# Summing the sixteen state contributions through accumulating transposes instead of identity matmuls

### Which function is being tuned?

```python
D, N = 256, 16                                   # channels, states
A_disc = jnp.exp(delta[..., None] * A)           # (B, T, D, N)
B_x = delta[..., None] * Bm[:, :, None, :] * x1[..., None]
def step(hc, inp):
    a, b = inp
    hc = a * hc + b
    return (hc, hc)
_, hs = jax.lax.scan(step, h0, (Ad_t, Bx_t))
y = jnp.einsum('tbdn,btn->btd', hs, Cm)          # the sum over the states
y = jax.nn.silu(g) * y                           # the gate
out = y @ out_W + out_b
```

### Which lines change?

The identity matmuls that sum the states are replaced by transposes that accumulate in `ps_y`: now the weighted states are the stationary operand and the identity moves, so `ps_y` holds the sum with tokens on the partitions. For each pair of states there are eight such transposes of 128x128. At the end ScalarE copies the bank to SBUF (`ysumT`, which lies in the memory of `u`), four transposes bring it back into `ps_y`, and only then comes the gate; `u` of the next sequence is written after those four. The strings in `ORDER` are laid anew for all engines. ScalarE's gains 8 steps `o`, TensorE's goes from 8 to 16 steps `o` and from 203 to 191 steps `w`. The strings are cut here.

```diff
--- before.py
+++ after.py
@@ -38,43 +38,43 @@
 ORDER = {
...
     "pe": """
-        wwwwpffccpffwwwwccppfwccfwwccpwccmccmccmmccmccmmcccwwccccccccccccccccccscwccwcccccscccsscNccscww
-        wwnsnpnsppsspopccffcpccwclclccflfwclpwwlwwwlfccfcwccwwwwwwmccmmcmccmccmmccwccwwcccccwccccccwwscc
...
-        swwwsssowwlwwwlllllwwwwwwwwwww
+        wccccccwwccccNcccccccccccwnpwnwncwcccwppfwfccwffwwcwwwppwcpfcccfcwwwwwwcccpmccmmcmccmccmmccccccw
+        ccwcccccccccccccccccsccccssccNcccccsnspsnnppsspsopcofcpfccclccfclflcclpwllfccfccwcmccmmwcmcmccmm
...
+        Ncsccccccscnsnnssssoowfwfwfflwlwwwwllwwwwwlffwwwwwwlmmmmwmwwmmwwwwwwsswwwwwwwwswwwwwwwswwswswwsw
+        swsoowwwwwwwwlwwlllwwllwww
     """,
 }
@@ -213,6 +213,7 @@
         bcrow = sb("bcrow", [P, RING, 2, 2, T])
         delta = sb("delta", [P, NC, T])
         u = sb("u", [P, NC, T])
+        ysumT = u[:].rearrange("p c t -> p (c t)").rearrange("p (t n) -> p t n", t=TT)
         zero = sb("zero", [P, NC, 2])
         zero_bf = sb("zero_bf", [P, P], BF16)
 
@@ -299,6 +300,7 @@
         bc_w, bc_r = sem("bc_w"), [sem(f"bc_r{i}") for i in range(RING)]
         ad_ps, bx_sb, hs_sb, y_ps = (sem(n) for n in ("ad_ps", "bx_sb", "hs_sb", "y_ps"))
         hc_dve, hc_pool = sem("hc_dve"), sem("hc_pool")
+        ysumT_sb, yT_ps = sem("ysumT_sb"), sem("yT_ps")
         yg_sb, mo_ps, x3_sb = sem("yg_sb"), sem("mo_ps"), sem("x3_sb")
         x2_sb, x2b_sb, x3b_sb = sem("x2_sb"), sem("x2b_sb"), sem("x3b_sb")
         lr_ps, lr_sb, lr_r, lo_ps, weff = (sem(n) for n in ("lr_ps", "lr_sb", "lr_r", "lo_ps", "weff"))
@@ -733,6 +735,11 @@
                             last = A(adisc[:, c, n, 1:T], delta[:, c, 1:T], ACT.Exp, scale=amat[:, c, 2 * j + n:2 * j + n + 1])
                         last.then_inc(ad_ps, 1)
 
+            def mamba_out(b):
+                yield
+                act.wait_ge(y_ps, b * 8 + 8)
+                A(ysumT, ps_y[:].rearrange("p (t n) -> p t n", t=TT), ACT.Copy).then_inc(ysumT_sb, 1)
+
             def lora_ffn(b):
                 yield
                 act.wait_ge(lr_ps, b + 1)
@@ -745,7 +752,7 @@
                     last.then_inc(h1_sb, 1)
                 exp_ln_tables()
 
-            run("act", x=(setup, (0,)), p=prep, c=core, n=norm, f=ffn, m=mamba, s=scan, l=lora_ffn)
+            run("act", x=(setup, (0,)), p=prep, c=core, n=norm, f=ffn, m=mamba, s=scan, o=mamba_out, l=lora_ffn)
 
 
         @block.vector
@@ -949,6 +956,8 @@
                     dve.wait_ge(delta_sb, b * 2 + c + 1)
                     if c == 0:
                         dve.wait_ge(xc_sb, b * 2 + 2)
+                        if not is_first(b):
+                            dve.wait_ge(yT_ps, b)
                     V.tensor_tensor(u[:, c], delta[:, c], xc[:, c], ALU.mult).then_inc(u_sb, 1)
 
             def scan(b):
@@ -974,7 +983,7 @@
 
             def mamba_out(b):
                 yield
-                dve.wait_ge(y_ps, b * 8 + 8)
+                dve.wait_ge(yT_ps, b + 1)
                 V.tensor_tensor(y[:], ps_y[:].rearrange("p (c t) -> p c t", c=NC), gsilu[:], ALU.mult).then_inc(yg_sb, 1)
                 yield
                 dve.wait_ge(mo_ps, b + 1)
@@ -1009,7 +1018,7 @@
                 return nc.tensor.transpose(o, i, ident[0:n, 0:n])
 
 
-            summing, scanned = [False], [0]
+            summing, scanned, opened = [False], [0], [0]
             pe.wait_ge(zero_set, 1)
             for _ in range(WARM_UP):
                 mm(ps_y[:], zero_bf[:], zero_bf[:].unsqueeze(1).to_broadcast([P, 4, P]))
@@ -1276,13 +1285,12 @@
                         if j == 0 and not is_first(b):
                             pe.wait_ge(yg_sb, b)
                         summing[0] = j < N // 2 - 1 or c < NC - 1
-                        for n in range(2):
-                            if j < N // 2 - 1:
-                                last = mm(ps_y[:].rearrange("p (c t) -> p c t", c=NC), ident[:], hs[:, j % HB, :, n],
-                                          start=(j == 0 and n == 0), stop=False)
-                            else:
-                                last = mm(ps_y[:, c * T:(c + 1) * T], ident[:], hs[:, j % HB, c, n], start=False,
-                                          stop=(c == NC - 1 and n == 1))
+                        for k in (range(NC) if j < N // 2 - 1 else (c,)):
+                            for n in range(2):
+                                for t in range(TT):
+                                    last = nc.tensor.matmul(
+                                        ps_y[:, t * DI + k * P:t * DI + (k + 1) * P], hs[:, j % HB, k, n, t * P:(t + 1) * P], ident[:],
+                                        is_transpose=True, start=(j == 0 and k == 0 and n == 0 and t == 0), stop=not summing[0] and n == 1 and t == TT - 1)
                     last.then_inc(y_ps, 1)
                 scanned[0] += 1
 
@@ -1294,11 +1302,20 @@
 
             def warm(_):
                 yield
-                if scanned[0] and not summing[0]:
+                if scanned[0] > opened[0] and not summing[0]:
+                    pe.wait_ge(ysumT_sb, scanned[0])
+                elif scanned[0] and not summing[0]:
                     pe.wait_ge(yg_sb, scanned[0])
                 zero_step()
 
             def mamba_out(b):
+                yield
+                pe.wait_ge(ysumT_sb, b + 1)
+                for c in range(NC):
+                    for t in range(TT):
+                        last = tr(ps_y[:, c * T + t * P:c * T + (t + 1) * P], ysumT[:, t, c * P:(c + 1) * P])
+                last.then_inc(yT_ps, 1)
+                opened[0] += 1
                 yield
                 pe.wait_ge(yg_sb, b + 1)
                 if b < BATCH - 1:
```

More of the change, by code:

```diff
@@ L40 @@
     "sp": """
-        pppppppcccppccpppcccrrprcrcrrrrppprppplpcclcrrrrrccrrrrppplpccrrrrpccrcrrlrrpppplpcpppccrrrrrrcc
-        rrrpppllcccpprrrrrccrrrpprppllcccrrrcrcpprrprprrppllcccrrrrcrcrrrrllrrrlrrrrrrll
+        ppppppcccppccppppcccrrrrccrrrppprrppplcccrrrrlccrrrrppprpppplcccrrrrcpcrrrrrppppllcprpcrrrrcccrr
+        rrpppllpcpppccrrrcrrpcrrrrpppllpccclrrrrrccrrrrppppllcccrrrrrccrrrrllrrrrrrrrrll
     """,
     "pool": """
-        xppppcppppccnppffpmpcuuuuuuuuuuuuuuuucnoplpplffpmcuuuuuuuuuuuuuuuucnolppplffpuuuuuuuuuuuuucmuucu
@@ L46 @@
-        nolppffppmuuuuuuuuuuuuuuuucclnolppffpplmuuuuuuuuuuuuuuuccunolpplffpcpmuuuuuuuuuuuuuuuunolcffcuuu
-        uuuuuuuuuuuumunollfflmuuuuuuuuuuuuuuuuoll
+        xppppcpppcpcnppffppcmuuuuuuuuuuuuuuucunopplpffclmpuuuuuuuuuuuuuuuucnolppplffcmuuuuuuuuuuuupuuuun
+        oclppffpmpluuuuuuuuuuuuuuuucncolppffppuuuuuuuuuuuuuuluccumnolppffplpuuuuuuuuuuuuuuucucmnollffuuu
+        uuuuuuuuuuucuumnolfflmuuuuuuuuuuuuuuuuoll
     """,
     "act": """
-        ppppppppppppxpppcxpxppccccccccccccccccccccccccccnpppffppppfcmpmmmpmmscccscccccscccscccssccccscss
@@ L51 @@
[L51 to L55, removed]
+        pppppppppppcppppxpxxppcccccccccccccccccccccccccccnpppffppppfpmmmpmmmccccssccccsscccsccccsscccsss
@@ L56 @@
+        cccscsccccssssncppppofpflpplpfmmmmpmmsscccccsccccscccssccccccsscscsccccsssccsssnppoppcplffpplpfm
+        mmmmmssccccccsscccsscccsscccpssccccccssccccsscssnoppppflfplppcfpmmpmmmmsscccscccccsssccscccssscc
+        ccccsccsscccsccssppnopppplffplcfmpmmpmmmssccccscccssccsccccccsscscsccccscscccssccssnppopfpflpplp
+        fpmmmpmmmscccsccccsccssccsccccssccsscscccscssccccssnolfflfcmmmmmmsscccccscccsscccscccccssscccsss
+        ccccsscccssnoffllfmmmmmmssssssssssssssssoll
     """,
     "dve": """
-        ppxxpxxxpccccccccccccccccccccccccccxxNxnnccnfffffccccpfffffccpccfccfcmcccccccmcccccmcmssssssssss
@@ L59 @@
[L59 to L63, removed]
@@ L64 @@
-        sssssssNsnsssnsnsfffoffoolfllffffffmllmmmsssssssssssssssssssssssssooollll
+        ppxxxxxxppcccccccccxcccxccccccccccccccNnnccnfffffccccpfffffcccpcfccfcccmcccccmcccccmcmssssssssss
+        ssssNssssssnssnsssnfffoffoccocccccplcplffffflccccxfcfcmccccclmccccccmmcsssssssssssssssssNsssnsss
+        ssnnoffofffoccccclpclpfffffcclccfccfmcccccccmcccccmmccssssssssssssNssssssssnssnsssnfffoffcolcocl
+        cclfffffpplfccfccmcccccccmccccccmcccmcsssssssssssssssssssNssnssssnccoonfolffffcclcccclpffffflpcc
@@ L65 @@
+        fccfmcccccccmccccccmmcsssssssssssssssssNsssnssnsssnffofffolccccocflcclffffpccplfccfcmcccclcccmcc
+        ccccmmcsssssssssssssssssssNsssnsssnonfoccofcfffclcclfffffcclccfccfmcccclcccmccccccmmcsssssssssss
+        sssssssNssnssnssnsffofffooflflfffffmllmmmsssssssssssssssssssssssssooollll
     """,
     "pe": """
-        ppppwwpppwppwwpxpppxccccccccccccxccccccwwcwpccccccccccccccccccccccccccccccccccccccNwcwwnncpnpccc
-        wwwwpffccpffwwwwccppfwccfwwccpwccmccmccmmccmccmmcccwwccccccccccccccccccscwccwcccccscccsscNccscww
@@ L74 @@
-        npnpswscspcowfpfcccffcllwwcwlpcwlwwwwlwcwflfccwwwcpwwwcmccmmccmccmccmwccmccccccccccccwwccccccccc
-        ssccwcscccNcccccscsccsnsnnssocclcwwcflflccfflwwwwwllccfwccfcwcwcwwwwmccmmccmccmccmwccmwccwwwwccc
```

(13 more changed lines are left out.)

### Where does the old version spend its time?

How to read it: one execution, slowest core, us unless ns; L and a number is a source line. 1 busy time by engine, 2 the same in 40 slices (tenths; PEclk the granted TensorE clock), 3 DMA queues, 4 the chain that set the end, 5 groups by cost and what they waited for, 6 DMA issues and landing times.

```text
span 794.7 us, 12170 instructions
## 1 busy us (share of the span) xinstructions
PE 689.8 (87%) x4422; PEld 415.3 (52%) x4422; DVE 612.7 (77%) x1083; ACT 410.1 (52%) x832; POOL 387.3 (49%) x475
## 2 busy tenths in 40 slices
PE   5558968999999899998999899999897999869677
PEld 2225536556654665555546565466454665446224
DVE  1268177999879897998798778998799579973692
ACT  1213533964478447834685348735682439533542
POOL 6532123774368534933495337834573017612571
PEclk6677999999999999999999899999899699988899
DMA  5331300560144103411443004510452005000410
GB/s 138 67 120 50 115 13 9 163 195 25 29 136 143 59 33 117 153 68 61 128 134 136 1 22 137 192 41 2 126 174 90 0 11 181 34 8 1 153 66 8
DMA packets 41241, 66.40 MB, mean 84 GB/s; under 512 B 8041, under 2 KB 30398, under 8 KB 38846
## 3 DMA queue, kind: packets, MB, share of 16 engines
q1 hardware_dynamic: 39006, 64.58, 25.2%
q10 hardware_dynamic: 2176, 1.05, 0.5%
HBM read 57.68 MB, written 7.86 MB: 82 GB/s over the span
## 4 chain that ended last, share of the span: by engine, by line
PE 46%; DVE 30%; issue 12%; ACT 6%; POOL 4%; DMA 1%; SPq 1%; DVEq 0%; ACTq 0%; POOLq 0%
PE ps_s L1005 11%; PE ps_f L1005 11%; PE ps_y L1005 10%; DVE shared L963 10%; PE ps_n L1005 7%; PE ps_v L1005 4%; DVE mx L865 4%; POOL shared L586 3%; ACT probs L670 2%; PE ps_f L1009 1%; DVE bn L783 1%; ACT ps_f L733 1%; DVE x L794 1%; DVE rec L888 1%; DVE shared L972 1%
## 5 line engine op out<-in xcount | busy, mean ns | idle before, releaser
L586 POOL TENSOR_TENSOR shared<-u,bcrow 128x512 f32<-128x512 f32 x128 | 200.1, 1593 | 64.1 <-DMA bcrow<-bc_dram 52.0
L963 DVE TENSOR_TENSOR_SCAN shared<-ps_f,shared 128x512 f32<-128x512 f32 x128 | 151.0, 1207 | 12.0 <-ACT ps_f L733 6.5
L865 DVE TENSOR_REDUCE mx<-ps_s 128x2 f32<-128x512 f32 (+1 forms) x192 | 125.7, 685 | 40.5 <-PE ps_s L1005 38.9
L1005 PE MATMUL ps_s<-stack_mem 72*128 72x128 bf16 (+3 forms) x1024 | 142.7, 257 | 6.9 <-DVE mx L865 5.5
L1005 PE MATMUL ps_y<-shared,ident 128*128 128x512 f32 (+1 forms) x288 | 124.9, 564 | 11.3 <-DVE shared L972 10.5
L733 ACT ACTIVATE ps_f<-delta,amat 128x255 f32<-128x255 f32 x256 | 109.8, 473 | 32.5 <-DVE shared L963 31.7
L1005 PEld LDWEIGHTS ps_s<-stack_mem 74*128 74x128 bf16 (+1 forms) x1024 | 83.3, 102 | 62.5 <-issue 17.6
L1005 PE MATMUL ps_y<-zero_bf 128*128 128x512 bf16 x419 | 112.8, 398 | 1.1 <-DVE zero_bf L806 1.1
L670 ACT ACTIVATE probs<-ps_s 128x512 f32<-128x512 f32 x192 | 103.5, 594 | 19.2 <-PE ps_s L1005 18.8
L972 DVE TENSOR_TENSOR shared<-shared,bcrow 128x1024 f32<-128x1024 f32 x56 | 82.3, 1470 | 1.6
L1005 PEld LDWEIGHTS ps_y<-shared,ident 128*128 128x128 f32 x288 | 51.3, 194 | 52.5 <-issue 32.4
(11 more groups left out here) (213 smaller groups left out, 1061.2 us busy)
## 6 DMA issues: line engine op xcount, KB each, us to landing
bcrow<-bc_dram SPq DMA_DIRECT2D x64, 512.0 KB, 4.2
stack_mem<-stack_dram SPq DMA_DIRECT2D x96, 192.0 KB
stack_dram<-parts SPq DMA_DIRECT2D x24, 256.0 KB, 4.1
x_tm<-in_L_attn_x_dram ACTq DMA_DIRECT2D x8, 128.0 KB, 2.8
xb<-in_L_attn_x_dram SPq DMA_DIRECT2D x8, 128.0 KB, 2.2
out_dram<-y_out SPq DMA_DIRECT2D x8, 128.0 KB, 2.1
fmem<-in_L_attn_conv_w_dram SPq DMA_DIRECT2D x1, 512.0 KB
lmem<-in_L_ffn_W_dram SPq DMA_DIRECT2D x2, 256.0 KB
```

The costliest lines, as they stand in the source:

```text
L586: G.tensor_tensor(bx[:, j % 2, c], u[:, c].unsqueeze(1).to_broadcast([P, 2, T]), bcrow[:, j % RING, 0], ALU.mult).then_inc(bx_sb, 1)
L865: V.tensor_reduce(mx[:, a, min(i, 1), hd[0]:hd[-1] + 1:2], ps_s[:, n % 2].rearrange("p (h n) -> p h n", h=len(hd)), AX.X, ALU.max).then_in ...
L963: V.tensor_tensor_scan(hs[:, j % HB, c].rearrange("p n t -> p (n t)"), ps_f[:, c, :], bx[:, j % 2, c].rearrange("p n t -> p (n t)"), 0.0, ...
L1005: return nc.tensor.matmul(o, lhsT, rhs, start=start, stop=stop, **kw)
```

### How fast was the old version?

| | before |
|---|---|
| median time of 3 runs | 803.4 us (797.03 to 807.55) |
| the profiled execution: its time / its span | 796.39 us / 794.7 us |
| TensorE busy | 689.8 us (87%), 4422 matmuls |
| VectorE busy | 612.7 us (77%) |
| ScalarE busy | 410.1 us (52%) |
| GpSimd busy | 387.3 us (49%) |
| mean granted TensorE clock | 0.931 |
| chain of waits, by engine | PE 46%, DVE 30%, issue 12%, ACT 6%, POOL 4% |

### What was predicted before the run?

The prediction took TensorE and VectorE to bound the kernel together where the change acts. From 803 us it took 24 us for shorter sums and added 6 us for the return path: about 785 us, range 771 to 803.

### Faster or slower?

Change in run time: +2.2%.

The change made the kernel slower: 811.49 us median of 20 runs (803.75 to 826.84) against 795.66 us median of 20 runs before (784.43 to 807.55), ratio 1.0218, 95% interval 1.0187 to 1.0249. The ratio leaves disturbed executions out, so it isn't exactly that of the medians. That the kernel is slower is clear of the noise; whether it is by more than 2% is not.

A forecast was written before the change was run, and what follows sets the result against it.

The forecast's parts named there:

- What bounds the kernel: In the scan beside the next attention: TensorE (1.72 us of sums per pair) and VectorE (3.69 us) bound the kernel together.
- The cost of a pair: TensorE's sum of two states: eight pipelined transposes at 0.9 to 1.0 us instead of four matmul records at 1.72 us.
- The gain that reaches the end: After the last scans and in attention stretches, where TensorE leads: 3 to 4 us saved per sequence, together about 24 us.
- The return path: Copy, four transposes and two handovers: about 1.5 us per sequence, bare in the last, partly covered elsewhere, about 6 us together.
- strongest way to the other side: VectorE's pace everywhere, bare return in all eight sequences, new order's waits: about 820 us; slower by over 2% given 0.08.
- Its first part: In the rival for about 820 us: VectorE's pace holds everywhere, so nothing of TensorE's freed time arrives.
- The base: Whole kernel before the change: the starting time of 803 us from which the forecast's gain and cost were counted.

### Why was the prediction wrong?

The main cause of the measured outcome, 2.2% slower, is that the shortened sums leave TensorE idle in the new order and its granted clock falls to the lower level more often: between 95 and 790 us it is 0.93, where the same order with the old sums has 0.98 and takes 797.56 us, 1.0004 times before. Old-style sums cut to half, with no transposes and no way back, lose 1.8% in this order. Matmuls of zeros in the freed time lift the clock to 0.97 and bring the loss from 2.2% to 1.1%, and from 1.6% to 0.4% where the return path (the copy and the transposes back) is left out as well. The return path is the smaller part: leaving it out alone took the ratio from 1.0218 to 1.0163, about 0.5%.

Point by point:

- **What bounds the kernel.** The prediction said that TensorE and VectorE bound the scans together. In the last sequence, with no attention beside it, VectorE does it alone: with half the sum, in the old order, the pairs still come every 3.51 us. Beside the attention both had a part: the fourth sequence's scans fell from 34.2 to 31.5 us, but the third's grew from 35.2 to 36.6 us, and the eight stages together take 267.6 us, against 268.0 us before.
- **The cost of a pair.** Forecast 0.9 to 1.0 us for eight transposes instead of 1.72 us; measured 0.87 us, a little better.
- **The gain that reaches the end (the step that failed).** Forecast "3 to 4 us per sequence where TensorE leads", 24 us together. Halving the sum in the old order, with nothing added, took 1.0043 times before (0.9981 to 1.0105): nothing is left of it at the end. Between the profiles of before and after, the eight scan stages went from 268.0 to 265.4 us. Two things stand in its place. TensorE led the chain of waits there, with 1.72 us for each pair, but VectorE stood right behind it at 3.69 us per pair, and the prediction counted a gain although it had named that. And the halved sums ran at a clock of 0.902 to 0.910 instead of 0.917 to 0.948; by the spread of single executions (about 4 us per 0.01) they gained some 6 us, an estimate, which the lower clock took back.
- **The clock.** The prediction had no term for it, and this is the larger omission. Between 95 and 790 us it went from 0.96 to 0.93, and in the new order, which has 0.98 with the old sums, this fall makes the bulk of the loss. A place to see it: in the first sequence TensorE waits 2.96 us with the transposes and 2.92 us with half the old sum, not 1.44 us, before the same step, and the next matmuls take 1.22 us in both instead of 0.71 us.
- **The return path.** Forecast 1.5 us per sequence, 6 us in all. The way is 1.4 us long in the trace, and leaving it out gave about 0.5%, 4 us, though the two intervals overlap (1.0187 to 1.0249 with it, 1.0096 to 1.0229 without); from the last scan to the gate the traces have 29.6 us with it and 25.8 us without. Right in size, as far as the noise lets one say.
- **The order.** The prediction's strongest way to the other side was VectorE's pace, the return path bare everywhere and waits of the new order, for 820 us. Its first part held in the main. The new order with the old sum took no more time (1.0004), nor did the new sum in the old order (1.0004 as well). What loses is the two together, and this was not foreseen. The new order had a higher clock in the first of these runs, though, 0.953 to 0.969, and was no faster for it, so it seems to cost time that only its higher clock covers.
- **The base.** The forecast started from 803.4 us, the median of three runs; twenty gave 795.66 us. The direction would be missed from either base.

What stays open: what the new order costs at an equal clock (some 13 us by the spread of the kernel before, an estimate beyond its range), why its clock falls further with short sums (0.98 to 0.91 or 0.93) than that of the old order (0.96 to 0.92 or 0.93), and the last 0.4% that the new sum costs with zeros and without the return path, whose interval (1.0003 to 1.0085) almost reaches none.

### What carries over to other kernels?

A share of the chain of waits is worth only the distance to the engine right behind it, so before work is made cheaper, leave half of it out in one run: here that showed at once that nothing was left of it, with the lower clock beside it. Work taken from TensorE can lower its clock for everything that follows, so read the granted clock by stretches, and ask which idle gap the shorter work opens; a mean over the whole span may hide it (0.931 and 0.928 here). Compare two runs of equal time by their clock too: one can hide a loss under a higher clock, the other a gain under a lower one. When an order of steps and a change come together, run each alone and both, for here neither alone cost anything in sum.

### What did the runs show of the hardware?

- TensorE's clock fell to the lower level (0.50) behind a stretch in which the engine was busy 1.09 of 4 us, in another kernel 1.08 of 4 us; where it was busy 2.97 of 4 us the clock stayed at 1.00. Matmuls of zeros raised it: between 95 and 790 us from 0.93 to 0.97, and a kernel with 598.06 us of TensorE work there was faster (1.0108 times before) than one with 570.59 us (1.0218). They didn't hold it everywhere: in one of the two runs with them it fell at the same place all the same (matmuls of 1.59 us instead of 0.87 us).
- Single executions of one kernel differ in their clock and, with it, in their time: 803.12 us at 0.917, 789.09 us at 0.948.
- An fp32 matmul against the identity is two records and a transpose of fp32 one: a pair of states fell from 1.72 to 0.87 us, a factor of two. The Trainium skill, "TensorE: Matmul & The Clock Gate", Terms, names a factor of four for FP32 in the transpose mode; in these runs, against the matmul with the identity, it was two, and the measurement decides.
- Transposes that accumulate in PSUM across the pairs of a sequence follow each other every 0.11 us (0.87 / 8), even though each loads another fp32 stationary operand, whose load is recorded with 0.15 us on average and overlaps the transposes. They keep the clock up like other matmuls: 0.93 between 95 and 790 us, where half the old sum, as long on TensorE, had 0.91 and 0.92.
